# Token tiles 4 to 15 of x gathered row by row from GpSimd, in place of one plain load from SyncE

### Which function is being tuned?

```python
x = x + L0_xattn(layernorm(x), ctx, ctx, Wq, Wk, Wv, Wo)   # 16 heads of 8, block pairs of 64 tokens
x = x + L0_ffn(layernorm(x), gate_w, experts, shared)      # 8 experts, 2 per token, and a shared one
x = x + L1_xattn(layernorm(x), ctx, Wq, bq, Wk, bk, Wv, bv)
x = x + L1_ffn(layernorm(x), w1, b1, w2, b2)               # quantized piecewise linear GELU

def _layernorm(x, axis=-1, eps=1e-05):
    m = jnp.mean(x, axis=axis, keepdims=True)
    v = jnp.var(x, axis=axis, keepdims=True)
    return (x - m) / jnp.sqrt(v + eps)
```

### Which lines change?

The plain load of tiles 4 to 15 leaves SyncE's list. GpSimd, ahead of all its other work, fills a table `row_of` (partition p, column t: p*16 + t, the row of `in_x` that holds token t*128 + p), waits for it, and issues twelve indirect transfers, one per tile, each of 128 rows of 512 bytes. Each adds 16 to the same semaphore, and VectorE waits for all 192.

```diff
@@ -236,6 +236,7 @@
         pblk = pblk_.rearrange("p (s t k) -> p s t k", s=2, t=2)
         p1T = pT_.rearrange("p (s t k) -> p s t k", s=2, t=2)
         stat1 = sb("stat1", [P, 2, 3, 2])
+        row_of = sb("row_of", [P, NT], mybir.dt.uint32)[:]
 
 
         wff = sb("wff", [P, F_COLS])
@@ -264,7 +265,7 @@
 
         S = {}
         for name in """
-            ctx_in0 ctx_in1 w_in w_rest_in const_in x_in x_rest_in gu_in down_in out_done
+            ctx_in0 ctx_in1 w_in w_rest_in const_in x_in x_rest_in rows_ready gu_in down_in out_done
             held zeros_set consts_set w_hi_ready w_lo_ready ctx_hi_ready ctx_lo_ready moments0 stats0 veps0 rstd0 xn_ready
             xT_done xT_hi_ready xT_lo_ready k0_done k0_kept k1_done k1_kept v_done v0_kept v1_kept q_done q_kept
             vblk_zero k_staged q_staged vblk_staged scores_done rowmax_ready diff_ready exp_done probT_done probT_kept
@@ -303,7 +304,6 @@
             sp.dma_start(ctxT[:, 0], ctx_d[:, pair(0)]).then_inc(S["ctx_in0"], 16)
             sp.dma_start(const[:], const_d).then_inc(S["const_in"], 16)
             sp.dma_start(ctxT[:, 1], ctx_d[:, pair(1)]).then_inc(S["ctx_in1"], 16)
-            sp.dma_start(x[:, 4:NT], x_d[:, 4:NT]).then_inc(S["x_rest_in"], 16)
             sp.dma_start(wraw[:, W_EARLY:W_COLS], w_d[:, W_EARLY:W_COLS]).then_inc(S["w_rest_in"], 16)
             sp.dma_start(bias_raw[:], bias_d).then_inc(S["bias_in"], 16)
             for g in range(2, NPAIR):
@@ -1049,7 +1049,7 @@
             split_weights_low(slice(0, W_EARLY), 1)
             dve.wait_ge(S["const_in"], 16)
             keep_projections(-1, 1, -1)
-            dve.wait_ge(S["x_rest_in"], 16)
+            dve.wait_ge(S["x_rest_in"], 16 * (NT - 4))
             keep_projections(0, 0, 0)
             split_weights_low(slice(W_EARLY, W_COLS), 2)
             dve.wait_ge(S["bias_hi"], 1)
@@ -1388,6 +1388,12 @@
         def _(pool):
             pool.wait_ge(S["consts_set"], 1)
             pool.sem_inc(S["rstd0"], 1)
+            pool.iota(row_of, [[1, NT]], base=0, channel_multiplier=NT).then_inc(S["rows_ready"], 1)
+            pool.wait_ge(S["rows_ready"], 1)
+            for t in range(4, NT):
+                pool.indirect_dma_start(x[:, t, :], None, x_d.rearrange("p t n -> (p t) n"),
+                                        bass.IndirectOffsetOnAxis(ap=row_of[:, t:t + 1], axis=0)).then_inc(
+                                            S["x_rest_in"], 16)
 
             def free_meanvar(norm):
 
```

### What did one profiled run look like?

One profiled execution on the slowest core, in us unless ns is written; L12 is line 12 of the kernel. 1 busy time (PEld: TensorE's weight loads), 2 busy tenths in 40 slices (PEclk: granted clock), 3 DMA queues, 4 the chain that ended last, 5 costly groups with the idle time before them and its releaser, 6 DMA issues.

```text
span 370.6 us, 9981 instructions
## 1 busy us (share of the span) xinstructions
PE 310.6 (84%) x3283; PEld 279.6 (75%) x3283; DVE 294.7 (80%) x795; ACT 230.0 (62%) x526; POOL 125.7 (34%) x245
## 2 busy tenths in 40 slices
PE   6777578777787779999999999999997686679854
PEld 4767456555565679999999999999996676579754
DVE  3888769999997797788787878888564778599994
ACT  3567476666663666776858676766446346467881
POOL 3545728878882410002020201010323566522000
PEclk9899969999998999999999999999999899869999
DMA  7415100000000000000000000000000000000001
GB/s 250 137 30 202 50 2 4 4 0 1 0 1 2 2 1 2 0 3 1 2 1 0 0 0 0 3 1 2 2 1 0 3 0 2 1 0 17 28 23 50
DMA packets 3570, 7.64 MB, mean 21 GB/s; under 512 B 400, under 2 KB 2448, under 8 KB 3408
## 3 DMA queue, kind: packets, MB, share of 16 engines
q1 hardware_dynamic: 3536, 7.22, 5.9%
HBM read 6.17 MB, written 1.05 MB: 19 GB/s over the span
## 4 chain that ended last, share of the span: by engine, by line
PE 51%; DVE 25%; issue 16%; ACT 3%; POOL 2%; DMA 1%; DVEq 1%; POOLq 0%; SPq 0%; ACTq 0%
PE ps L472 20%; PE ps L486 6%; PE ps L497 4%; DVE arena_f L1080 4%; PE ps L499 3%; PE ps L498 3%; DVE arena_f L1332 3%; DVE arena_f L1351 2%; DVE arena_f L1322 2%; DVE rowmax L1070 2%; PE ps L609 2%; PE ps L290 1%; DVE xn L1013 1%; DMA x<-in_x 1%; DVE moments L1003 1%
## 5 line engine op out<-in xcount | busy, mean ns | idle before, releaser
L835 ACT ACTIVATE arena_f<-ps 128x176 f32<-128x176 f32 x160 | 50.8, 319 | 44.8 <-PE ps L472 42.4
L1175 DVE SCALAR_TENSOR_TENSOR arena_f<-arena_f,wexp,ps 128x176 f32<-128x176 f32 x160 | 59.0, 392 | 7.8 <-ACT arena_f L835 4.5
L472 PE MATMUL ps<-gu_hi,xT_hi 128*128 128x352 f32 x160 | 57.4, 359 | 4.1 <-DVE arena_f L1175 4.1
L1402 POOL COPY mean<-meanvar 128x2 f32<-128x2 f32 (+1 forms) x32 | 7.0, 217 | 153.1 <-DVE meanvar L1007 142.0
L472 PE MATMUL ps<-gu_hi,xT_lo 128*128 128x352 f32 x160 | 52.2, 326 | 0.0
L472 PE MATMUL ps<-gu_lo,xT_hi 128*128 128x352 f32 x160 | 51.9, 325 | 0.0
L1183 DVE TENSOR_TENSOR arena_r<-ps,arena_r 128x512 fp32r<-128x512 f32 x64 | 39.6, 622 | 7.4 <-ACT arena_r L841 5.3
L841 ACT CAST arena_r<-ps 128x512 fp32r<-128x512 f32 x64 | 33.9, 535 | 7.0 <-PE ps L486 3.3
L486 PE MATMUL ps<-const,arena_f 128*128 128x128 f32 x224 | 34.7, 274 | 0.0
L472 PEld LDWEIGHTS ps<-gu_hi,xT_hi 128*128 128x128 f32 x160 | 30.4, 190 | 5.0 <-DVE arena_f L1175 4.7
L497 PE MATMUL ps<-arena_r,down_hi 128*128 128x256 f32 x112 | 33.6, 300 | 0.5 <-DVE arena_r L1183 0.4
(11 more groups left out here) (151 smaller groups left out, 874.1 us busy)
## 6 DMA issues: line engine op xcount, KB each, us to landing
arena_f<-in_gu SPq DMA_DIRECT2D x1, 1760.0 KB, 7.5
arena_f<-in_ctx SPq DMA_DIRECT2D x8, 128.0 KB, 2.4
out<-x SPq DMA_DIRECT2D x8, 128.0 KB, 1.9
arena_f<-in_down SPq DMA_DIRECT2D x1, 896.0 KB, 5.0
x<-in_x SPq DMA_DIRECT2D x1, 768.0 KB, 6.7
arena_f<-in_w SPq DMA_DIRECT2D x1, 384.0 KB, 3.1
arena_f<-in_w SPq DMA_DIRECT2D x1, 261.0 KB, 7.0
const<-in_const SPq DMA_DIRECT2D x1, 259.0 KB, 4.3
```

The lines of the kernel that those rows point to most:

```text
L472: mm = pe.matmul(ps[:, bank_of(i, u), 0:UW], a[:, s, i * P:(i + 1) * P], b[:, u * UW:(u + 1) * UW], start=(k == 0), stop=(k == 2))
L835: act.activation(silu[:, b], ps[:, b, 0:INTER], ACT.Silu).then_inc(S["silu_done"], 1)
L1175: dve.scalar_tensor_tensor(out=hid[:, i, u * INTER:(u + 1) * INTER], in0=silu[:, bank_of(i, u)], scalar=wexp[:, s, i, u:u + 1], in1=ps[:, ...
```

### How long did it take before?

| what | value |
|---|---|
| time, median of 2 runs | 373.0 us (372.73 to 373.26) |
| the profiled execution's own time | 372.38 us |
| its span | 370.6 us |
| PE, DVE, ACT, POOL busy, share of the span | 84%, 80%, 62%, 34% |
| chain that ended last, share by engine | PE 51%, DVE 25%, issue 16%, ACT 3%, POOL 2%, DMA 1% |
| mean granted TensorE clock | 0.961 of full speed |

### Did it help?

Slower: a run takes 2.6% more time than it did.

With the twelve gathers the kernel takes 384.5 us (384.26 to 384.81, two runs) where it took 373.0 us. The medians differ by 11.5 us, 3.1%; the ratio on record is 1.026, with a 95% interval of 1.014 to 1.038: slower for certain, while these two runs alone leave open whether by more than 2%. The profiled execution's span grew by 11.9 us, from 370.6 to 382.5 us.

A forecast was written before the change was run, and what follows sets the result against it. The first 20 us were taken as bound by the VectorE-GpSimd-VectorE ring. Table 0.5 plus gathers 15.1 us, less 5 free, made the mean 10.6 us late; with 1 us landing, 373.0 + 11.6 = about 385 us, range 379 to 393.

The forecast's parts named there:

- The step that the first stage is bound by this ring, and that a late first mean delays everything: First 20 us: VectorE's moments, GpSimd's mean and reciprocal deviation, VectorE's normalising bind; delaying the first mean delays all eight pairs.
- The step that GpSimd has about 5 us free: Start of GpSimd's program: free from about 1.3 us until its first work at 6.38 us, about 5 us.
- The filling of the table (the iota) and its wait: On GpSimd ahead of the gathers: the iota and its wait take 0.5 us.
- The price of a gather: On GpSimd ahead of the first mean: an estimated 1.26 us each, 15.1 us for twelve.
- The landing of the last gather: Behind the first pair: the last gather lands a few us after its issue and adds about 1 us.
- The sum: Whole kernel: first mean 10.6 us late plus 1 us of landing, 373.0 + 11.6 = about 385 us.
- The step that nothing behind could win the time back: Behind the first mean: each engine works in program order, so nothing was seen that could recover the delay.
- The rival, a gather as cheap as SyncE's issue and no loss: On GpSimd: gathers at 0.43 us each, 5.2 us in all, only fill the gap; 374 us; within 2% given 0.11.

### Why was the prediction right?

The forecast was 385 us with a range of 379 to 393, and the time is 384.5 us.

**Main cause.** The kernel is 11.5 us slower because twelve gathers hold GpSimd from 2.41 to 17.77 us, ahead of the first mean of the layer norm, which thereby moves from 6.38 to 17.77 us. The reciprocal deviation made from it, which VectorE waits for, comes 10.9 us late at the first pair and 11.2 us at the eighth; the first stage is a ring of VectorE, GpSimd and VectorE again, and all eight pairs of tiles pass it. With the gathers writing to a place nobody reads and the data brought by the old load, the kernel still took 384.0 us; with no gather at all and GpSimd busy as long with 24 powers that nobody reads, 383.9 us; with three gathers, which end before 6.38 us, and the rest by a plain load, 372.85 us beside 372.88 us.

**The step that the first stage is bound by this ring, and that a late first mean delays everything, held.** VectorE had the moments ready at 6.14 us and then stood idle for 12.29 us until the reciprocal deviation came.

**The step that GpSimd has about 5 us free held.** Its constants are set at 1.33 us and its first work came at 6.38 us. With only three gathers they end at 6.11 us and GpSimd still waits 0.32 us for the moments.

**The filling of the table (the iota) and its wait, put at 0.5 us, took 1.1 us**, from 1.33 to the first gather at 2.41 us. The iota itself is 0.14 us; 0.66 us pass between it and the first gather.

**The price of a gather, put at 1.26 us, is 1.25 us**, and 15.4 us for all twelve, two of which took longer, instead of 15.1. That the estimate came so near is luck. It was taken from an arithmetic instruction over 128x512, which is no measure of a gather; the traces split the 1.25 us otherwise, into 0.94 us of work and 0.30 us between two. Twelve plain loads issued by GpSimd took 0.54 us each, so some 0.7 us of a gather belongs to its list of rows. The Trainium skill ("DMA: Bandwidth & Descriptors", section "SWDGE vs HWDGE vs iDMA") says that GpSimd computes in software the descriptors of whatever it issues, while SyncE's are made by hardware; 1.25 and 0.54 us on GpSimd beside 0.43 us on SyncE go the same way, though no row splits off the making of descriptors. Another section of that page of the Trainium skill ("Anatomy of one DMA — SWDGE (gpsimd) path") calls the making of descriptors a small part of a transfer's time; a gather of 128 rows holds GpSimd for 0.94 us and lands 2.6 us after its issue (median), so, if that hold is this work, it is not small here, and the measurement decides.

**The landing of the last gather, put at 1 us, cost nothing.** This was a mis-sized term: 0 measured. The profile's view of the line that issues the gathers has, for the changed kernel (duration ns min/median/max, first and last start us):

```profile
L1394 POOL DMA_INDIRECT x<-in_x,row_of x12: 940/944/1378, 2.4 to 16.8; - x12
...
DMA to landing us min/median/max: 2.6/2.6/5.7
```

The median gather lands 2.6 us after its issue, the last one therefore by about 20.4 us, and VectorE passes its wait for the rows only after the normalising and the moments of the next pair, at 22.0 us; it was ScalarE that released it then.

**The sum came out by misses of opposite sign.** The first mean was put 10.6 us late and was 11.4 us late, for the table and the two long gathers. Of this 0.5 us came back at once, as the mean itself took 0.20 in place of 0.71 us, which the forecast didn't have; so the pair was 10.9 us late, and the 1 us of landing was not there.

**The step that nothing behind could win the time back held in the sum only.** Three reciprocal deviations, each the same one before and then after the change, by GpSimd's timeline:

```profile
36.99 0.70 POOL L1405 TENSOR_TENSOR rstd<-veps,minus_half 128x2 f32 x1 [0.25 <-POOL veps L1403]
69.94 0.70 POOL L1405 TENSOR_TENSOR rstd<-veps,minus_half 128x2 f32<-128x2 f32 x1 [0.18 <-POOL veps L1403]
125.99 0.70 POOL L1405 TENSOR_TENSOR rstd<-veps,minus_half 128x2 f32<-128x2 f32 x1 [0.18 <-POOL veps L1403]
```

```profile
48.21 0.69 POOL L1411 TENSOR_TENSOR rstd<-veps,minus_half 128x2 f32 x1 [0.25 <-POOL veps L1409]
79.96 0.70 POOL L1411 TENSOR_TENSOR rstd<-veps,minus_half 128x2 f32<-128x2 f32 x1 [0.18 <-POOL veps L1409]
137.99 0.70 POOL L1411 TENSOR_TENSOR rstd<-veps,minus_half 128x2 f32<-128x2 f32 x1 [0.18 <-POOL veps L1409]
```

The lag is 10.9 us at the first pair, 11.2 us at the end of the projections, 10.0 us in the attention and 12.0 us at the start of the expert stage, and it stays near that to the end: the profiled span grew by 11.9 us. 1.2 us were won and 2.0 us lost again, and the forecast had neither.

**The rival, a gather as cheap as SyncE's issue and no loss, failed on its premise**: 1.25 us, not 0.43. Not even plain loads were that cheap: twelve of them from GpSimd, at 0.54 us each, took 376.7 us beside 372.9 us.

### What carries over to other kernels?

Before work is put on an engine, ask what that engine does next and when it is first wanted: an engine 34% busy can be the one that everything waits for in its first 20 us. The free time ahead of that work is a budget (here 5 us: the table and three gathers), and what goes beyond it is paid: 11.4 us beyond it cost 11.5 us, 3.8 us (with six gathers) 3.4 us, and 2.2 us (with twelve plain loads) 3.9 us, of which only about 2 us go by this rule. Twelve row-by-row gathers cost GpSimd 15.4 us where SyncE's one plain load of the same twelve tiles cost 0.43 us of issue, so a gather whose rows are regular is better a plain transfer of an engine that has time. Gathers placed behind GpSimd's first urgent work, as far as the data isn't needed, may be cheaper too; this was not tried.

### What did the hardware show unexpectedly?

In the changed kernel TensorE's granted clock falls at other places of the work than before. By windows (stretch, us, PE, PEld, DVE, ACT, POOL busy with counts, granted clock, DMA share, GB/s), the kernel before around the start of the attention and of the expert stage, and then the changed kernel in matching stretches, the last of them longer as the work took longer:

```profile
45.00:50.00 5.00, 1.56 (x18) 0.84 (x19) 4.97 (x9) 2.14 (x6) 2.78 (x6) 0.85 0.00 0
50.00:55.00 5.00, 4.85 (x72) 4.15 (x74) 2.03 (x4) 4.05 (x9) 0.90 (x1) 0.50 0.01 3
...
116.00:120.00 4.00, 3.65 (x17) 3.17 (x15) 2.77 (x15) 1.27 (x4) 1.07 (x3) 0.60 0.00 0
120.00:125.00 5.00, 3.36 (x21) 3.05 (x21) 3.66 (x15) 1.58 (x6) 0.00 (x0) 0.98 0.00 0
```

```profile
56.30:61.30 5.00, 2.11 (x18) 1.11 (x19) 4.97 (x10) 2.21 (x5) 2.78 (x6) 0.59 0.00 0
61.30:66.30 5.00, 4.72 (x95) 3.63 (x94) 2.64 (x5) 4.32 (x10) 1.36 (x3) 0.73 0.01 3
...
126.30:130.30 4.00, 3.64 (x17) 3.38 (x15) 2.03 (x13) 1.27 (x4) 1.07 (x3) 0.68 0.00 0
130.30:136.30 6.00, 3.96 (x16) 3.38 (x17) 3.84 (x15) 1.22 (x4) 0.00 (x0) 0.72 0.00 0
```

A granted clock of 0.50 is the lower level, 1.2 GHz; 1.00 is 2.4 GHz; what lies between is a stretch with both. Before, TensorE had little to do just ahead of the fall near 50 us (1.56 us of 5). After the change the fall comes earlier within the same work, more of it while TensorE has only 2.11 us of work in 5 us, so less of the busy stretch runs slow: that goes with the 1.2 us won. At the expert stage the changed kernel falls a second time, 0.72 where before had 0.98, and one product of 128x352 takes 0.49 us there in place of 0.32: that goes with the 2.0 us lost. That the clock is the cause of these two differences is argued from the traces, not tested by a run of its own. Nor does a delay of 11 us by itself decide where the clock falls. With 24 powers on GpSimd in place of the gathers the first pair was just as late, and the clock fell around the start of the attention as in the kernel before:

```profile
56.30:61.30 5.00, 1.68 (x19) 0.96 (x20) 4.97 (x10) 2.24 (x5) 2.78 (x6) 0.89 0.00 0
61.30:66.30 5.00, 4.86 (x75) 4.15 (x77) 1.92 (x4) 4.05 (x9) 0.79 (x1) 0.50 0.02 3
```

There the lag stayed at 11.2 us through that stretch, and nothing was won: the fall of the clock and the 1.2 us go together in both kernels, and what moves the fall stays open. With 36 warm-up products on TensorE in place of 7 ahead of the first pair, and the gathers as in the changed kernel, the lag at the first reciprocal deviation of the attention was 12.6 us where the changed kernel's was 10.0, after projections that ended alike (11.1 and 11.2 us late). Differences of 1 to 2 us between two versions of this kernel can be of this kind, and a single pair of times should not be explained by the edit: the kernel before alone, on one chip, took from 370.74 to 374.77 us, at mean granted clocks from 0.968 to 0.948.
